# Moving late expert products, value projections and small copies around a top-four selection, with fewer fills

## The chip, the cores and the metric

One Trainium2 chip, all 8 cores, one launch. Every core runs the same program on its own rotation of the inputs and writes its own 2 of the 16 output samples; the cores exchange nothing. The metric is the device time in microseconds (us) of the slowest core. Engines: TensorE (PE in the profile), VectorE (DVE), ScalarE (ACT), GpSimd (POOL) and SyncE (SP).

## The reference, cut to what matters

Two transformer layers on x of 16 samples x 100 rows x 256 columns, with a context of 16 x 361 x 192. Each sublayer adds `tanh(gate)` times its output.

```
x = x + tanh(g_xattn[0]) * xattn0(layernorm(x), ctx)      # 16 heads, then a two-layer MLP
x = x + tanh(g_ffn[0])   * keyed_experts(layernorm(x))    # below
x = x + tanh(g_xattn[1]) * xattn1(layernorm(x), ctx)      # 8 heads of 64
x = x + tanh(g_ffn[1])   * linear_experts(layernorm(x))   # below

keyed_experts:
  q = batch-normalised hidden @ Wq                        # statistics over all samples
  s0, s1 = cosine of q's halves with 32 keys each, 8 heads
  top 4 of s0, top 4 of s1; their 16 sums, softmax over them; idx picks rows of the experts
  out = sum up[idx] * gelu(down[idx] . hidden) * w

linear_experts (on a sample):  out = sum over e of  (x @ w1[e]) @ w2[e]
```

The last sublayer has no non-linearity between `w1` and `w2`, so the kernel builds one 256 x 256 matrix `prod = sum over e of w1[e] @ w2[e]` on every core, over the launch's 16 slices of the experts' hidden units, and multiplies by it once at the end.

## The kernel before, in words

The program is written engine by engine in explicit order, and semaphores alone tie the engines together. There is no scheduler: the order of calls in the blocks `act`, `dve` and `pe` is the order in which each engine works.

Stage 1, up to about 337 us, is a loop over all 16 samples (every core needs the batch statistics of all of them): layer 0's attention and MLP. The matrix `prod` grows beside it: three slices early, ten as `expert_product` at particular steps (L1610), and the last three (`LATE`) after the loop, as six *late halves* (`late_half`, L2035 to L2043): four f32 matrix products of 128x256 each for one half `mo` of the rows, collected in PSUM banks 3 and 4. DVE adds the two banks to `prod` at L1457, and the first transposes of attention 1 (L1931), which use the same banks, wait for that (`late_added`).

Stage 2 is the keyed experts for the core's own two samples, m = 0 and 1. PE computes the key scores and norms (`key_scores`: L2053, L2058, L2061) from the queries `qn`, which ACT makes (L958 for m = 0) and whose squares DVE makes (L1309). DVE selects: `largest` (L1323), `mark` (L1333), `keep`, `softmax`, `cross` (L1358), `halve` (L1372), `weigh` (L1380, writes `gw`). PE transposes `gw` (`put_gates`, L1863), ACT copies it (`gT`, L909), PE multiplies (`put_ffn`, L1870), DVE adds the result (`after_ffn`, L1385) and normalises (L1014, writes `xl`). PE transposes that (`put_x3`), ACT copies it (`xT`, L909), and `head_queries` (L1906) starts attention 1.

Beside the selection PE fills its time with `own_products`, the keys and values of attention 1 for the core's own samples: fourteen uses, of which 4 to 6 and 11 to 13 are values (L1598, five instructions each) and 7 to 10 keys of the second sample (L1595, five each). ACT drains them from PSUM (L763, L765).

Stage 3 is attention 1 in eight heads for each of the two samples: scores (L1920), row maxima on DVE (L1423), exponentials on ACT (L915), transposes (L1931), copies (L922), products with the values (L1941). The second sample's gates, expert output and queries are woven into the first sample's heads.

`fill(n, bank)` issues n products of the identity with itself (L273) whose result nobody reads.

An f32 product is one instruction in the program's order and two records in the trace (three instructions of L2039 are x6 there); the products of L1595 and L1598 are one record each.

Of the kernel before, what the change touches and what calls it, by code (L numbers as in the profile page):

```python
# [24 lines left out]
B, S, D = 16, 100, 256  # L25
# [6 lines left out]
H1, D1 = 8, 64  # L32
# [10 lines left out]
def program(nc, x, ctxT, g_xattn, g_ffn, Wq0, bq0, Wk0, bk0, Wv0, bv0, W1, b1, W2, b2, Wqf, bqf, gamma, beta,  # L43
            key0, key1, downT, wqfT, up, Wq1, Wk1, Wv1, Wo1, bo1, w1T, w2, out):
    with ExitStack() as stack:
# [8 lines left out]
        def bank(n, *dims, parts=128, dt=F32):  # L54

            size = 1
            for d in dims:
                size *= d
            ap = psum[0:parts, n, 0:size] if dt == F32 else psum[0:parts, n, :].bitcast(dt)[:, 0:size]
            if len(dims) == 1:  # L60
                return ap
            names = " ".join("abc"[:len(dims)])
            return ap.rearrange(f"p ({names}) -> p {names}", **{n: d for n, d in zip("abc", dims)})
# [301 lines left out]
        with nc.Block() as block:  # L365
# [333 lines left out]
            def _(act):  # L699
# [57 lines left out]
                def drain_own(*uses):  # L757

                    for n in uses:
                        i, kind, c = OWN[n]  # L760
                        act.wait_ge(own_full, n + 1)
                        if kind == "K":
                            nc.scalar.activation(kT1(i, c), bank(OWN_BANK[n], M), ACT.Copy).then_inc(own_free, 1)  # L763
                        else:
                            nc.scalar.activation(v1(i)[0:MSIZE[c], c, :, :], bank(OWN_BANK[n], H1, D1, parts=MSIZE[c]),  # L765
                                                 ACT.Identity).then_inc(own_free, 1)
# [139 lines left out]
                def drain(m, name, dst, src):  # L906

                    act.wait_ge(f_full[m], f3(name) + 1)
                    nc.scalar.activation(dst, src, ACT.Copy).then_inc(f_free[m], 1)  # L909

                def exponential(b, h):

                    k, n = a3(f"s{h}", b)
                    act.wait_ge(negmax_ready, H1 * b + h + 1)
                    nc.scalar.activation(p1[:, h % 4, :], bank(k, M, parts=S), ACT.Exp, bias=negmax[:, h:h + 1],  # L915
                                         accum_out=den1[b][:, h:h + 1]).then_inc(a_free[k], 1)
# [7 lines left out]
                def weigh_exponentials(m):  # L924

                    act.wait_ge(cosine_ready, m + 1)
                    nc.scalar.activation(expo[:, m], cosine[:, m], ACT.Exp).then_inc(expo_ready, 1)
# [41 lines left out]
                weigh_exponentials(0)  # L969
                drain_scores(1)  # L970
                drain_own(7, 8, 9, 10, 11)
                weigh_exponentials(1)
                drain_own(12)
                drain(0, "gT", gT[:], bank(6, 2, S))
                drain_own(13)
                drain(0, "x3T", xT[:], bank(6, 2, S))
                act.wait_ge(a_full[0], 1)
                nc.scalar.activation(qz1[:], bank(0, 4, S), ACT.Copy, scale=D1 ** -0.5).then_inc(a_free[0], 1)
                for b in range(NB):
                    exponential(b, 0)  # L980
                    exponential(b, 1)
                    for h in range(H1):
                        drain_transposed(b, h)
                        if b >= 1 and h == 0:
                            drain(b - 1, "oT", oT[:], bank(5 + b, 4, S))
                        if h + 2 < H1:
                            exponential(b, h + 2)
                        if b + 1 < NB:
                            if h == 2:
                                drain(b + 1, "gT", gT[:], bank(7 + b, 2, S))  # L990
                            if h == 5:
                                drain(b + 1, "x3T", xT[:], bank(7 + b, 2, S))
                        if b >= 1 and h == 6:
                            drain(b - 1, "x4T", xT2[:], bank(5 + b, 2, S))
                drain(NB - 1, "oT", oT[:, 0:2], bank(5 + NB, 4, S)[:, 0:2])
# [5 lines left out]
            def _(dve):  # L1001
# [417 lines left out]
                def row_maxima(b, *heads):  # L1419
                    for h in heads:  # L1420
                        k, n = a3(f"s{h}", b)
                        dve.wait_ge(a_full[k], n + 1)
                        nc.vector.tensor_reduce(negmax[:, h:h + 1], bank(k, M, parts=S), AX.X, ALU.max,  # L1423
                                                negate=True).then_inc(negmax_ready, 1)
# [27 lines left out]
                keep(1)  # L1452
                softmax(1)
                cross(1, 0, 1)
                dve.wait_ge(late_full, len(LATE))
                for mo in range(2):
                    nc.vector.tensor_tensor(prod[:, mo, :], bank(3 + mo, D), prod[:, mo, :], ALU.add).then_inc(late_added, 1)  # L1457
                row_maxima(0, 0, 1)
                halve(1, 4)
                row_maxima(0, 2)  # L1460
                halve(1, 2, 1)
# [20 lines left out]
            def _(pe):  # L1482
# [440 lines left out]
                def transposed(b, h):  # L1923
                    k, n = t3(h, b)
                    if n == 0:
                        pe.wait_ge(late_added, 2)
                    need(pe, t_free[k], n)
                    sk, sn = a3(f"s{h}", b)
                    pe.wait_ge(a_free[sk], sn + 1)
                    for mc in range(3):  # L1930
                        last = nc.tensor.transpose(bank(3 + k, 3, S, parts=MSIZE[2])[:, mc, :], p1[:, h % 4, MSTART[mc]:MSTART[mc] + MSIZE[2]], ident[0:S, 0:S])  # L1931
                    last.then_inc(t_full[k], 1)
# [99 lines left out]
                nc.tensor.matmul(psum[:, 5, 16:20], samedim[:], spreads, start=True, stop=True).then_inc(summed, 1)  # L2032
                own_products(4, 5)

                def late_half(e, mo, last_half, first=0, end=4):  # L2035

                    pe.wait_ge(e_loaded[e % SLOTS], 32 * (e // SLOTS) + 32)
                    for k in range(first, end):
                        last = nc.tensor.matmul(bank(3 + mo, D), e1[:, e % SLOTS, k, 128 * mo:128 * mo + 128], e2[:, e % SLOTS, k, :],  # L2039
                                                start=e == LATE[0] and k == 0, stop=e == LATE[-1] and k == 3)  # L2040
                    if last_half:
                        last.then_inc(late_full, 1)

                pe.wait_ge(own_free, 4)
                late_half(LATE[0], 0, False, 0, 3)

                def key_scores(m):

# [15 lines left out]
                key_scores(0)  # L2064
                own_products(6)
                pe.wait_ge(own_free, 5)
                late_half(LATE[0], 0, False, 3)
                late_half(LATE[0], 1, True)
                key_scores(1)
                own_products(7, 8, 9, 10)  # L2070
                late_half(LATE[1], 0, False)
                own_products(11, 12)
                late_half(LATE[1], 1, True)
                put_gates(0)
                own_products(13)
                pe.wait_ge(weights_loaded, 3 * 16)
                put_ffn(0)
                late_half(LATE[2], 0, False)
                late_half(LATE[2], 1, True)
                put_x3(0)  # L2080
                pe.wait_ge(n2_ready, NB)
                fill(2, 5)
                head_queries(0)
                fill(6, 5)
                pe.wait_ge(own_free, 14)
                for b in range(NB):
                    if b == 0:
                        head_scores(0, 0)
                        fill(8, 5)
                    for h in range(H1):  # L2090
                        if h % 2 == 0 and h + 2 < H1:
                            head_scores(b, h + 2)
                        transposed(b, h)
                        if b >= 1 and h == 0:
                            put_o(b - 1)
                        if h >= 1:
                            attend(b, h - 1)
                        if b >= 1:
                            if h == 1:
                                put_y(b - 1)  # L2100
                            if h == 5:
                                put_x4(b - 1)
                            if h == 7:
                                put_out(b - 1)
                        if b + 1 < NB:
                            if h == 2:
                                put_gates(b + 1)
                            if h == 3:
                                put_ffn(b + 1)
                            if h == 5:  # L2110
                                put_x3(b + 1)
                            if h == 6:
                                head_queries(b + 1)
                    if b + 1 < NB:
                        head_scores(b + 1, 0)
                    if b == NB - 1:
                        pe.wait_ge(pv_free, NB)
                        put_transposed(b, "oT", o, 2)
                    attend(b, H1 - 1)
                    if b + 1 < NB:  # L2120
                        fill(4, 0)
# [56 lines left out]
```

## Time and profile before

| | us |
|---|---|
| median of 3 runs (lowest, highest) | 425.67 (425.35, 428.9) |
| the profiled execution's own time | 426.54 |
| its span on the slowest core (core 5) | 424.8 |
| its spans on the other cores | 420.2 to 424.0 |

The span runs from the first to the last instruction of one core. Every time of a row further down counts from the start of core 5's span. PE is busy for 400.2 us of it, DVE for 305.5, ACT for 214.9 and POOL for 125.3. From 357 us on the order of work in the code can be followed instruction by instruction in the trace.

### The profile page before, as it was taken

The numbers are of one execution on the slowest core, as the hardware profiler recorded it, in microseconds if no ns is written. First come the engines' busy times: TensorE is split into PE (matmuls) and PEld (weight loads), VectorE is DVE, ScalarE is ACT, GpSimd is POOL, SyncE is SP. The second block draws the span as 40 slices with busy tenths as digits, with TensorE's granted clock in tenths as the row PEclk, the third lists the DMA queues.
The fourth block names the chain that finished last, engine by engine and source line by source line (L and its number), as shares of the span: only waits on it lengthen the run. The fifth ranks groups of instructions, "written<-read, shape, count | busy, mean of one in ns | idle before, by whom it ended". The sixth has DMA issues, their size and how long they took to land.

```text
span 424.8 us, 10426 instructions; the slowest of 8 cores (420.2 to 424.8 us)
## 1 busy us (share of the span) xinstructions
PE 400.2 (94%) x4101; PEld 344.9 (81%) x4101; DVE 305.5 (72%) x664; ACT 214.9 (51%) x475; POOL 125.3 (29%) x203
## 2 busy tenths in 40 slices
PE   7699999999989998899999998999989999999996
PEld 6578788889878897789887987888778888887785
DVE  5888786878778787578788877878662445987442
ACT  5435473836465564546383646646354453525360
POOL 6324243314223144304142325403010211520100
PEclk9999999999999999899999999999999999999999
DMA  7997997778775969667746958687670700000000
GB/s 184 308 242 188 251 268 171 205 169 210 179 189 145 228 161 199 178 138 209 169 133 139 271 128 240 177 242 212 155 260 2 220 5 2 0 2 1 2 2 19
DMA packets 44280, 65.87 MB, mean 155 GB/s; under 512 B 6904, under 2 KB 38856, under 8 KB 44232
## 3 DMA queue, kind: packets, MB, share of 16 engines
q1 hardware_dynamic: 43400, 64.58, 58.3%
q8 instruction: 33, 0.54, 0.6%
q10 hardware_dynamic: 832, 0.63, 0.5%
q14 instruction: 15, 0.12, 0.1%
HBM read 40.64 MB, written 6.76 MB: 112 GB/s over the span
## 4 chain that ended last, share of the span: by engine, by line
PE 83%; DVE 6%; ACT 4%; issue 3%; DMA 1%; POOL 1%; SPq 1%; DVEq 0%
PE psum L1489 12%; PE psum L1576 8%; PE psum L1610 8%; PE psum L1558 8%; PE psum L1729 7%; PE psum L1739 6%; PE psum L1537 5%; PE psum L1621 3%; PE psum L2039 2%; PE psum L1519 2%; DVE mx L1040 2%; ACT prob L754 2%; PE psum L1712 2%; PE psum L1598 2%; PE psum L1941 2%
## 5 line engine op out<-in xcount | busy, mean ns | idle before, releaser
L1040 DVE TENSOR_REDUCE mx<-psum 100x4 f32<-100x1444 f32 (+1 forms) x72 | 106.7, 1492 | 19.9 <-PE psum L1537 18.6
L754 ACT ACTIVATE prob<-psum 120x800 f32<-120x800 f32 (+1 forms) x96 | 78.3, 843 | 32.1 <-PE psum L1558 31.6
L1558 PE MATMUL psum<-qstack,kstack 128*122 128x200 f32 x384 | 58.1, 286 | 1.0 <-ACT prob L754 0.8
L1558 PEld LDWEIGHTS psum<-qstack,kstack 128*122 128x122 f32 x384 | 49.4, 186 | 4.7 <-ACT prob L754 2.1
L1489 PE MATMUL psum<-wctx,cparts 128*122 128x256 f32 x240 | 39.2, 294 | 1.6 <-DVE wctx L263 1.4
L1610 PE MATMUL psum<-e 128*128 128x256 f32 x160 | 38.6, 384 | 0.0
L1489 PE MATMUL psum<-cparts,wctx 128*128 128x362 f32 x160 | 34.3, 343 | 2.5 <-issue 1.6
L1576 PE MATMUL psum<-prob,v 120*32 120x100 f32 (+1 forms) x1536 | 36.5, 250 | 0.1
L1576 PEld LDWEIGHTS psum<-prob,v 120*32 120x32 f32 (+1 forms) x1536 | 33.1, 109 | 3.1 <-issue 3.0
L1489 PEld LDWEIGHTS psum<-wctx,cparts 128*122 128x122 f32 x240 | 31.5, 184 | 4.2 <-issue 1.8
L832 ACT ACTIVATE hT<-psum,b1s 128x100 f32<-128x100 f32 x60 | 15.8, 346 | 36.8 <-PE psum L1729 36.8
L588 POOL TENSOR_TENSOR qm<-qT,pairmask 128x400 f32<-128x400 f32 x16 | 13.6, 852 | 64.2 <-DVE qT L1029 64.1
L1610 PEld LDWEIGHTS psum<-e 128*128 128x128 f32 x160 | 28.9, 190 | 3.9 <-issue 0.8
L1537 PE MATMUL psum<-khi,qparts 32*100 32x362 f32 x256 | 26.4, 400 | 5.8 <-ACT prob L754 3.5
L245 POOL TENSOR_TENSOR cparts<-ctx,cparts 128x362 fp32r<-128x362 f32 x16 | 15.4, 964 | 55.4 <-ACT cparts L240 55.4
L1739 PE MATMUL psum<-w2s,hT 128*100 128x256 f32 x120 | 30.2, 397 | 0.8 <-ACT hT L832 0.8
L1729 PE MATMUL psum<-oT,w1s 128*128 128x100 f32 x240 | 30.4, 280 | 0.5 <-ACT oT L825 0.5
L1729 PEld LDWEIGHTS psum<-oT,w1s 128*128 128x128 f32 x240 | 27.9, 191 | 3.1 <-issue 2.5
L1489 PEld LDWEIGHTS psum<-cparts,wctx 128*128 128x128 f32 x160 | 25.8, 189 | 5.4 <-issue 4.2
L1052 DVE TENSOR_TENSOR qstack<-psum,partmask 32x1600 fp32r<-32x1600 bf16 x16 | 29.3, 1830 | 0.5
L595 POOL TENSOR_TENSOR qparts<-qm,qparts 128x400 fp32r<-128x400 f32 x16 | 16.8, 1053 | 39.1 <-ACT qparts L740 39.1
L747 ACT ACTIVATE v<-psum 120x256 f32<-120x256 f32 (+1 forms) x48 | 18.4, 384 | 16.3 <-PE psum L1489 16.2
(273 smaller groups left out, 737.8 us busy)
## 6 DMA issues: line engine op xcount, KB each, us to landing
kstack<-khi SPq DMA_DIRECT2D x128, 90.5 KB, 3.3
qstack<-qout SPq DMA_DIRECT2D x48, 200.0 KB, 4.1
e<-in_w1T SPq DMA_DIRECT2D x16, 512.0 KB, 5.8
e<-in_w SPq DMA_DIRECT2D x16, 512.0 KB, 7.5
qout<-qparts SPq DMA_DIRECT2D x16, 400.0 KB, 3.4
kstack<-klo SPq DMA_DIRECT2D x64, 90.5 KB, 3.3
ctx<-in_ctxT SPq DMA_DIRECT2D x15, 361.0 KB, 4.5
xs<-in_x SPq DMA_DIRECT2D x6, 200.0 KB
```

The costliest lines, as they stand in the source:

```text
L595: nc.gpsimd.tensor_tensor(qlo[:, b % 2], qm[:], qhi[:, b % 2].bitcast(F32), ALU.subtract).then_inc(q_lo, 1)
L747: nc.scalar.activation(v0[0:MSIZE[mc], b % 3, mc, :, 0:D0], bank(bk, H0, D0, parts=MSIZE[mc]), ACT.Identity).then_inc(ring_free[bk], 1)
L754: nc.scalar.activation(prob[0:MSIZE[mc], mc, 8 * h:8 * h + 8, :].rearrange("p (g j) s -> p g (j s)", g=2), psum[0:MSIZE[mc], 2 * h:2 * h + ...
L1040: nc.vector.reduce_max(mx[:, 4 * q + 2 * c + a:4 * (q + heads):4], psum[0:S, q:q + heads, 0:M], AX.X).then_inc(quad_free, 1)
L1052: nc.vector.tensor_tensor(qstack[96:128, b % 2, :, :, :, :].rearrange("p q c a s -> p (q c a) s"), mpart[96:128].unsqueeze(1).broadcast_to ...
L1489: last = nc.tensor.matmul(dst(bk), lhs, rhs, start=j == 0, stop=j == len(pairs) - 1)
L1537: nc.tensor.matmul(bank(q, MP, parts=S), qhi[rows, b % 2, c, a, :], khi[rows, b % 2, c, :], start=True, stop=True).then_inc(quad_full, 1)
L1558: last = nc.tensor.matmul(bank(2 * h + q // 2, 4 * S, parts=MWIDE)[:, 2 * S * (q % 2):2 * S * (q % 2) + 2 * S], kstack[:, b % 2, h, q, chu ...
L1576: last = nc.tensor.matmul(psum[32 * j:32 * j + 32, 6, g * S:(g + 1) * S], v0[0:MSIZE[mc], b % 3, mc, 4 * g + j, :], prob[0:MSIZE[mc], mc, ...
L1610: last = nc.tensor.matmul(bank(bk, D), e1[:, e % SLOTS, k, 128 * mo:128 * mo + 128], e2[:, e % SLOTS, k, :], start=k == 0, stop=k == 3)
L1729: last = nc.tensor.matmul(bank(7, 4, S)[:, mo, :], w1s[:, k, 128 * mo:128 * mo + 128], oT[:, k, :], start=k == 0, stop=k == 1)
L1739: last = nc.tensor.matmul(bank(7, D, parts=S), hT[:, k, :], w2s[:, k, :], start=k == 0, stop=k == 3)
```

## The change

On PE: three instructions of the first late half stood ahead of `key_scores(0)`; they now stand with the rest of that half behind `own_products(6)`. `own_products(12)` goes behind `put_gates(0)` and `own_products(13)` behind `put_x3(0)`. The second half of `LATE[1]` goes behind `put_ffn(0)`, and the second half of `LATE[2]` between the first and the second pair of head scores. The fills there were 2, 6 and 8 and are now 2 and 2. Each half now signals `late_full` by itself, and a transpose waits for the bank that it uses alone.

On DVE: the maxima of heads 0 and 1 stand ahead of the two additions to `prod`. On ACT: the copy `gT` goes ahead of the drain of value 12, and `x3T` ahead of that of value 13; the second sample's `gT` and `x3T` copies each go ahead of one exponential.

```diff
@@ ACT
                 drain_own(7, 8, 9, 10, 11)
+                drain(0, "gT", gT[:], bank(6, 2, S))
+                drain_own(12)
                 weigh_exponentials(1)
-                drain_own(12)
-                drain(0, "gT", gT[:], bank(6, 2, S))
+                drain(0, "x3T", xT[:], bank(6, 2, S))
                 drain_own(13)
-                drain(0, "x3T", xT[:], bank(6, 2, S))
...
-                        if h + 2 < H1:
-                            exponential(b, h + 2)
                         if b + 1 < NB:
                             if h == 2:
                                 drain(b + 1, "gT", gT[:], bank(7 + b, 2, S))
                             if h == 5:
                                 drain(b + 1, "x3T", xT[:], bank(7 + b, 2, S))
+                        if h + 2 < H1:
+                            exponential(b, h + 2)
@@ DVE
                 cross(1, 0, 1)
-                dve.wait_ge(late_full, len(LATE))
+                row_maxima(0, 0, 1)
                 for mo in range(2):
+                    dve.wait_ge(late_full, mo + 1)
                     nc.vector.tensor_tensor(prod[:, mo, :], bank(3 + mo, D), prod[:, mo, :], ALU.add).then_inc(late_added, 1)
-                row_maxima(0, 0, 1)
@@ PE
                     if n == 0:
-                        pe.wait_ge(late_added, 2)
+                        pe.wait_ge(late_added, k + 1)
...
-                def late_half(e, mo, last_half, first=0, end=4):
+                def late_half(e, mo):
...
-                    if last_half:
+                    if e == LATE[-1]:
                         last.then_inc(late_full, 1)
-
-                pe.wait_ge(own_free, 4)
-                late_half(LATE[0], 0, False, 0, 3)
...
                 own_products(6)
                 pe.wait_ge(own_free, 5)
-                late_half(LATE[0], 0, False, 3)
-                late_half(LATE[0], 1, True)
+                late_half(LATE[0], 0)
+                late_half(LATE[0], 1)
                 key_scores(1)
                 own_products(7, 8, 9, 10)
-                late_half(LATE[1], 0, False)
-                own_products(11, 12)
-                late_half(LATE[1], 1, True)
+                late_half(LATE[1], 0)
+                own_products(11)
                 put_gates(0)
-                own_products(13)
+                own_products(12)
                 pe.wait_ge(weights_loaded, 3 * 16)
                 put_ffn(0)
-                late_half(LATE[2], 0, False)
-                late_half(LATE[2], 1, True)
+                late_half(LATE[1], 1)
+                late_half(LATE[2], 0)
                 put_x3(0)
                 pe.wait_ge(n2_ready, NB)
+                own_products(13)
+                head_queries(0)
                 fill(2, 5)
-                head_queries(0)
-                fill(6, 5)
                 pe.wait_ge(own_free, 14)
                 for b in range(NB):
                     if b == 0:
                         head_scores(0, 0)
-                        fill(8, 5)
+                        late_half(LATE[-1], 1)
+                        fill(2, 5)
```

PE's order where the key scores of the first sample begin, before. The three rows after the late ones are `key_scores(0)`.

```order
L1598 MATMUL psum<-wctx,cparts 122x512 x10
L2039 MATMUL psum<-e 128x256 x3
L2053 MATMUL psum<-wq,qn 100x128 x2
L2058 MATMUL psum<-ones,qsq 100x4 x4
L2061 MATMUL psum<-wq,qn 100x128 x2
L1598 MATMUL psum<-wctx,cparts 122x512 x5
L2039 MATMUL psum<-e 128x256 x5
```

The same place now (the lines of `key_scores` are 2050, 2055 and 2058).

```order
L1598 MATMUL psum<-wctx,cparts 122x512 x10
L2050 MATMUL psum<-wq,qn 100x128 x2
L2055 MATMUL psum<-ones,qsq 100x4 x4
L2058 MATMUL psum<-wq,qn 100x128 x2
L1598 MATMUL psum<-wctx,cparts 122x512 x5
L2039 MATMUL psum<-e 128x256 x8
```

Three late instructions left the place ahead of the scores; all eight now stand behind value 6.

PE from the transpose of `xl` to the second pair of head scores, as a difference.

```order
 L1863 MATMUL psum<-ident,xl 128x100 x2
+L1598 MATMUL psum<-wctx,cparts 122x512 x5
+L1906 MATMUL psum<-xT,wq 128x100 x8
 L273 MATMUL psum<-ident 128x128 x2
-L1906 MATMUL psum<-xT,wq 128x100 x8
-L273 MATMUL psum<-ident 128x128 x6
 L1920 MATMUL psum<-prob,w1s 100x361 x2
-L273 MATMUL psum<-ident 128x128 x8
+L2039 MATMUL psum<-e 128x256 x4
+L273 MATMUL psum<-ident 128x128 x2
 L1920 MATMUL psum<-prob,w1s 100x361 x2
```

Value 13 stands ahead of the queries, whose fills moved behind them; a late half and two fills stand between the pairs of scores, where eight fills stood.

ACT beside it, as a difference; the three L765 are the values 11, 12 and 13.

```order
 L765 ACTIVATE v<-psum 120x512
+L909 ACTIVATE gT<-psum 128x200
+L765 ACTIVATE v<-psum 120x512
 L927 ACTIVATE xs<-xs 100x512
-L765 ACTIVATE v<-psum 120x512
-L909 ACTIVATE gT<-psum 128x200
+L909 ACTIVATE xT<-psum 128x200
 L765 ACTIVATE v<-psum 121x512
-L909 ACTIVATE xT<-psum 128x200
```

Both copies moved ahead of one value's drain, as their products moved on PE.

## Rows read from the trace of the kernel before

**Rows 1.** Page, busy time: us, share of the span, instructions

```profile
PE 400.2 (94%) x4101; PEld 344.9 (81%) x4101; DVE 305.5 (72%) x664; ACT 214.9 (51%) x475; POOL 125.3 (29%) x203
```

**Rows 2.** Spans of the cores, the fastest and the slowest

```profile
core 4: 420.2 us, clock 1.000
core 5: 424.8 us, clock 0.996
```

**Rows 3.** Chain of waits of core 5: start, us on it, engine, line

```profile
357.53 1.29 PE psum L2039 x6
...
359.26 0.62 PE psum L2058 x8
...
360.40 1.17 PE psum L1598 x5
...
363.73 0.53 PE psum L2053 x4
...
365.51 3.32 PE psum L1595 x20
...
376.90 3.45 PE psum L2039 x16
...
380.53 0.47 PE psum L273 x4
381.00 1.99 PE psum L1906 x16
382.99 1.36 PE psum L273 x12
384.35 0.78 PE psum L1920 x4
385.13 1.98 PE psum L273 x16
```

**Rows 4.** Timeline of DVE, core 5: start, us, line, operation [idle before <-releaser]

```profile
357.58 0.58 DVE L1309 TENSOR_TENSOR qsq<-qn 128x400 f32<-128x400 f32 x1 [0.55 <-ACT qn L958]
...
366.38 0.16 DVE L1314 TENSOR_SCALAR xs<-psum 100x16 f32<-100x16 f32 x1
...
372.75 0.43 DVE L1380 TENSOR_TENSOR gw<-wt,hidden 100x256 f32<-100x256 f32 x1
...
376.94 0.48 DVE L1385 SCALAR_TENSOR_TENSOR xs<-psum,tgate,xs 100x256 f32<-100x256 f32 x1 [0.55 <-PE psum L1870]
...
379.32 0.41 DVE L1014 TENSOR_SCALAR xl<-xs,mv,rstd 100x256 f32<-100x256 f32 x1
...
384.64 0.74 DVE L1457 TENSOR_TENSOR prod<-psum,prod 128x256 f32<-128x256 f32 x2
385.30 0.96 DVE L1423 TENSOR_REDUCE xs<-psum 100x1 f32<-100x361 f32 x2
386.18 1.21 DVE L1372 TENSOR_TENSOR prob<-prob 100x1024 f32<-100x1024 f32 x1
...
393.35 0.48 DVE L1385 SCALAR_TENSOR_TENSOR xs<-psum,tgate,xs 100x256 f32<-100x256 f32 x1 [1.92 <-PE psum L1870]
```

**Rows 5.** Timeline of ACT, core 5

```profile
356.83 0.72 ACT L958 ACTIVATE qn<-qall,small 128x400 f32<-128x400 f32 x1 [2.33 <-DVE small L1302]
...
396.90 0.33 ACT L909 ACTIVATE xT<-psum 128x200 f32<-128x200 f32 x1
```

**Rows 6.** Timeline of PE, core 5

```profile
395.92 0.39 PE L1863 MATMUL psum<-ident,xl 100*128 100x100 f32 x2
...
397.37 2.00 PE L1906 MATMUL psum<-xT,wq 128*128 128x100 f32 x16 [0.23 <-ACT xT L909]
```

**Rows 7.** Busy time by stretch, core 5: stretch, length, PE, PEld, DVE, ACT, POOL, PEclk, DMA

```profile
170.00:172.00 2.00, 0.62 (x6) 0.47 (x3) 1.66 (x1) 1.26 (x5) 0.66 (x1) 1.00 1.02 253
174.00:176.00 2.00, 2.00 (x7) 1.37 (x5) 0.56 (x3) 0.00 (x0) 0.00 (x0) 0.50 0.94 292
390.00:397.40 7.40, 7.17 (x62) 5.59 (x58) 3.75 (x12) 5.07 (x17) 1.47 (x3) 1.00 0.00 1
```

More of the change, by code:

```diff
@@ L2033, in _ @@
                 own_products(4, 5)
-                def late_half(e, mo, last_half, first=0, end=4):
+                def late_half(e, mo):
                     pe.wait_ge(e_loaded[e % SLOTS], 32 * (e // SLOTS) + 32)
-                    for k in range(first, end):
+                    for k in range(4):
                         last = nc.tensor.matmul(bank(3 + mo, D), e1[:, e % SLOTS, k, 128 * mo:128 * mo + 128], e2[:, e % SLOTS, k, :],
                                                 start=e == LATE[0] and k == 0, stop=e == LATE[-1] and k == 3)
-                    if last_half:
+                    if e == LATE[-1]:
                         last.then_inc(late_full, 1)
-                pe.wait_ge(own_free, 4)
-                late_half(LATE[0], 0, False, 0, 3)
                 def key_scores(m):
```

## The prediction

> **What bounds the kernel now.** The page's busy times come first: PE works for 94% of the span, the others far less [rows 1], so a change counts if it shortens PE's stream or a wait of PE's. Next are the cores. The fastest and the slowest lie 4.6 us apart [rows 2], but this change begins at 357 us of core 5's span, and from there on all cores run the same instructions; what parts them happened before, so the change should move them all alike. The chain of waits then shows what holds the end [rows 3]: from 357 to 397 us it is almost all PE, yet three of its pieces are fills, 0.47 + 1.36 + 1.98 = 3.81 us. A fill is no work. It stands where PE would otherwise idle, so PE in that stretch is not the bound; something that it waits for is. The timeline of DVE shows what: from the first key scores to the first row maxima DVE runs the selection with scarcely a gap, and what idle time there is has PE as its releaser (0.55 us before 376.94, 1.92 us before 393.35) [rows 4]. So I follow DVE to the first maxima, and PE behind them.
>
> **The change, part by part.** All times are of core 5.
>
> *Late instructions out of the way of the first key scores.* Three late instructions take 1.29 us and end at 358.82 [rows 3]. The queries were ready at 356.83 + 0.72 = 357.55 [rows 5] and their squares at 357.58 + 0.58 = 358.16 [rows 4]. The scores now start at about 357.6, and the norms, which stood at 359.26 [rows 3], wait for the squares: 358.2. All that the selection hangs on comes 1.05 us earlier. The removed instructions return behind value 6. That costs the second sample's scores: value 6 ends at 359.35 + 1.17, two whole halves take 3.45 (the x16 row), so `key_scores(1)` starts at 363.97 instead of 363.73 and ends its norms 1.3 us later, at about 365.25. DVE asks for them at 366.38 - 1.05 = 365.33 [rows 3, 4]. It fits, by 0.1 us; if it doesn't, the gain of 1.05 shrinks by what is missing, no more than 0.25.
>
> *Value 12 behind the gates, value 13 and a late half behind the expert output.* `gw` ends at 372.75 + 0.43 - 1.05 = 372.13 [rows 4]. PE arrives there at 363.97 + 1.78 (the second sample's scores, 365.51 - 363.73) + 3.32 + 1.73 + 1.17 = 371.97 [rows 3], so it now waits some 0.2 us. Then 0.2 for the transposes, 1.17 for value 12 (under which ACT copies `gT`) and 0.9 for the expert output (four records at the 0.216 us of a late record) put its end at 374.5. DVE reaches the addition after the first eight replacements: it came there at 376.94 - 0.55 = 376.39 [rows 4], now at 375.34. The output is there, so the 0.55 us of idle time go. DVE gains 1.05 + 0.55 = 1.6 us. On ACT value 12 comes before the second exponential of the cosines, which has 4 us until DVE wants it; I cost that at nothing.
>
> *Queries of head 0 and the fills.* PE's stream from 374.5: two late halves to 377.95; `xl` is ready at 379.32 + 0.41 - 1.6 = 378.15 [rows 4], so PE waits 0.25; transposes 0.2, value 13 1.17, queries 1.99: 381.55. ACT scales the queries (0.5, taken between its copy's 0.33 and its affine pass's 0.72 [rows 5]) under a fill of 0.47, and the first scores take 0.78: ready at 382.95 [rows 3]. DVE is free of `cross` at 384.64 - 1.6 = 383.05 and now takes the maxima at once, where the two additions and 385.30 - 384.64 = 0.66 us stood first [rows 4]. **The first maxima start 2.25 us earlier**, at 383.05. PE is ready 0.1 us before that; here the two engines meet.
>
> *The late half between the score pairs.* PE: 382.95 + 1.73 + 0.47 of fills = 385.15 for the second pair, against 385.13 + 1.98 = 387.11 [rows 3]: 1.95 us earlier. The two exponentials that it needs move with the maxima, and run beside the late half. DVE pays: its second addition waits for the half that ends at about 384.7, some 0.4 us of idle time, and the halving that started at 386.18 starts at 385.15 [rows 4], only 1.05 us earlier. It ends at 386.35, 0.45 us after the second pair of scores is ready. This delays head 2's maximum but not PE, which first has the transposes of heads 0 and 1 and a product. Bounds: nothing of it reaches PE, or all 0.45.
>
> *The copies before exponentials.* For the second sample DVE idled 1.92 us until the expert output [rows 4], so that comes with PE, 2 us earlier; for this ACT's exponential of head 4 waits for a copy, 0.33 us, with slack against scores 6 and 7. The transposes of `xl` were at 395.92 and landed at 396.31, but ACT copied them from 396.90 on, behind an exponential, and PE idled 0.23 us before the queries [rows 5, 6]. Now the copy goes first. PE comes at 397.37 - 0.23 - 2.0 = 395.15 and finds it done. **Queries of the second sample start 2.2 to 2.4 us earlier.** From 397.37 on nothing is changed, and all inputs shift together: the remaining 27.4 us of the span stay.
>
> *Fewer fills.* Twelve instructions less, 3.81 - 0.94 = 2.87 us of PE; not a gain beside the others but what makes room for them. Sixteen fills were cover: 1.73 us of late work and value 13 now take their place. What if the cover were too thin? At the full clock the trace shows the stretch from 390 to 397.4, with no fill in it and many transposes, PE busy for 7.17 of 7.40 us [rows 7]. In the changed stretch my gaps are 0.2, 0.25 and 0.1 us, shorter still. I cost the clock at nothing.
>
> The Trainium skill ("TensorE: Matmul & The Clock Gate", Part 4: PE-mode transpose) says that a transpose does not count as engine activity as a product does. By that rule the stretch above should have lost its full clock; the row disagrees with it here.
>
> **Sum.** 2.3 us off the profiled execution's 426.54 gives 424.2. The median of the runs, 425.67, lies 0.87 under that execution, so the expected median is 423.4. Ends of the sum: least 1.05 (only the first step carries through), most 2.87.
>
> **The rivals.**
> *DVE sets the pace after the first scores.* The halving chain gained only 1.05 us and head 2's maximum at most 1.6. If PE turns out to hang on head 2's and 3's exponentials from there on, the end gains about 1.3: 424.4. For it: DVE has no slack at the second addition. Against: before the change head 2's maximum waited for PE, and PE has two transposes and a product to do first. 0.20.
> *PE alone is the bound.* The chain is nearly all PE, and if the gaps I put at 0.2 us do not open, the end gains all 2.87: 422.8. Against: `gw` stands on DVE's chain, which does not shrink with PE's. 0.14.
> *The clock falls; slower.* Fills are what PE does while it waits. On core 5 PE was busy 0.62 of 2 us from 170 on, and from 174 to 176 the granted clock was 0.50, 1.2 GHz instead of 2.4 [rows 7]. At that level PE's stream takes twice its time, so a stretch of t us at 1.2 GHz costs t/2; it decides from t = 4.6 us on, between 378 and 400. If it costs what parts core 5 from core 4, 4.6 us [rows 2], the median is 423.4 + 4.6 = 428.0. The skill's rule on transposes would bring just this. Against: the full clock at 390 to 397.4, and no gap of mine is like that one. 0.04.
> *The change does nothing* because each step is eaten by a wait that the rows don't show: 425.7. 0.04.
>
> **Numbers.** The forecast gets 0.58. With 0.9 us for the scatter between executions (that of the profiled one to the median), it runs from 422.5 to 424.3 by itself; with the rivals of 422.8 and 424.4 and the same scatter the range is 421.8 to 425.4. About 1% is what a measurement of this kernel can tell from no change, and 1% is 4.3 us. No case gains that much; only scatter could bring it: 0.04. Slower by over 1% would take a clock lost for over 13 us: 0.02. Within 1%: 0.94.
>
> **What would show it.** In the changed kernel: the first key norms 1 us earlier, or less if the squares were not the wait; no idle time on DVE before the first expert output; late additions behind the first maxima, with about 0.4 us idle before the second; PE's second pair of scores 2 us earlier, its second queries 2.2 to 2.4 us earlier with the `xT` copy ahead of an exponential; from there to the end 27.4 us as before. Wrong would be: PE waiting more than 0.3 us at the gates or before the transposes of head 0, idle time before the products of heads 1 to 3, or a granted clock under 1 after 357 us.

## The result and the profile after

The changed kernel takes 423.63 us (median of 20 runs, 422.83 to 428.22), the kernel before 425.70 (20 runs, 424.64 to 428.9). The ratio is 0.9957 with a 95% interval of 0.9940 to 0.9975: 1.8 us less, between 1.1 and 2.5. The medians by themselves differ by 2.1 us. The forecast was 423.4 within 421.8 to 425.4. Some executions run slow, with the cores of one die at a lower clock (442.81 to 480.07 us in the runs below); medians, ratios and intervals leave them out.

In the profiled execution core 3 is the slowest; the fastest and the slowest core are:

```profile
core 0: 418.3 us, clock 0.999
core 3: 421.6 us, clock 1.000
```

Spans of single cores, as [rows 2] has them, can't show 2 us. A finer measure can. Both kernels do the same up to DVE's sum over the batch's queries (L1279), which starts at 351.63 us on core 5 before and at 350.33 on core 3 after. The **tail** is the time from there to the core's last instruction: 73.12 us before (median of the eight cores, 73.06 to 73.17) and 71.18 after (71.07 to 71.27). It is a core's span less the start of L1279 on that core, and since spans are given to 0.1 us, a tail is good to 0.05 us. The change is worth **1.94 us**, about the same on every core, and what else differs between two executions happened ahead of L1279.

DVE of the changed kernel, core 3 (start, us, line, operation, idle time before it and its releaser):

```profile
350.33 0.58 DVE L1279 TENSOR_REDUCE small<-psum 128x4 f32<-128x404 f32 x1 [0.53 <-PE psum L2021]
...
357.82 0.17 DVE L1314 TENSOR_SCALAR xs<-psum 100x16 f32<-100x16 f32 x1 [0.96 <-PE psum L2055]
...
370.65 0.43 DVE L1380 TENSOR_TENSOR gw<-wt,hidden 100x256 f32<-100x256 f32 x1
...
374.20 0.48 DVE L1385 SCALAR_TENSOR_TENSOR xs<-psum,tgate,xs 100x256 f32<-100x256 f32 x1
...
381.91 0.97 DVE L1423 TENSOR_REDUCE xs<-psum 100x1 f32<-100x361 f32 x2
382.81 0.42 DVE L1458 TENSOR_TENSOR prod<-psum,prod 128x256 f32<-128x256 f32 x1
383.87 0.42 DVE L1458 TENSOR_TENSOR prod<-psum,prod 128x256 f32<-128x256 f32 x1 [0.65 <-PE psum L2039]
384.22 1.22 DVE L1372 TENSOR_TENSOR prob<-prob 100x1024 f32<-100x1024 f32 x1
385.35 0.53 DVE L1423 TENSOR_REDUCE xs<-psum 100x1 f32<-100x361 f32 x1
```

The 0.55 us of idle time ahead of the expert output [rows 4] are gone, the maxima stand ahead of the additions, and the second addition waits 0.65 us for its late half. The chain of waits of the same core (start, us on it; `issue` is time in which the engine waited for nothing that the profile shows):

```profile
356.40 0.65 PE psum L2050 x4
357.05 0.73 PE psum L2055 x8
...
370.71 0.47 issue
371.18 0.36 PE psum L1863 x2
...
381.06 0.85 PE psum L1920 x4
381.91 1.93 PE psum L2039 x8
383.84 0.44 PE psum L273 x4
384.28 0.78 PE psum L1920 x4
...
394.30 1.82 PE psum L1906 x16
```

The fills of [rows 3] have shrunk from 3.81 us, and a late half stands where the largest of them stood. PE waits 0.47 us at the gates. Set against the kernel before, each time counted from the core's L1279, in us:

| event | before | after | earlier | predicted |
|---|---|---|---|---|
| key norms on DVE | 8.29 | 7.49 | 0.80 | 1.05 |
| gw starts | 21.12 | 20.32 | 0.80 | 1.05 |
| first expert output added | 25.31 | 23.87 | 1.44 | 1.6 |
| first maxima | 33.67 | 31.58 | 2.09 | 2.25 |
| DVE's first halving of sample 1 | 34.55 | 33.89 | 0.66 | 1.05 |
| PE's second pair of scores | 35.42 | 33.88 | 1.54 | 1.95 |
| second sample's queries | 45.74 | 43.80 | 1.94 | 2.2 to 2.4 |
| end of the core | 73.12 | 71.18 | 1.94 | 2.3 |

From the second sample's queries to the end it is 27.38 us in both, as the prediction has it.

### The profile page after: what moved, and what is told of

It is laid out like the page before. It is cut to its first block, busy times and chain, and to the rows that moved or that the text cites. A ratio compares the mean times of both kernels' runs of the same rounds, so it can differ in the third digit from the quotient of the medians.

```text
span 421.6 us, 10378 instructions; the slowest of 8 cores (418.3 to 421.6 us)
## 1 busy us (share of the span) xinstructions
PE 396.2 (94%) x4077; PEld 341.3 (81%) x4077; DVE 305.8 (73%) x664; ACT 214.9 (51%) x475; POOL 125.3 (30%) x203
## 4 chain that ended last, share of the span: by engine, by line
PE 76%; SPq 7%; DVE 5%; ACT 4%; DMA 3%; issue 3%; POOL 1%; DVEq 0%; ACTq 0%
PE psum L1489 11%; PE psum L1610 9%; PE psum L1558 8%; PE psum L1576 7%; PE psum L1729 7%; PE psum L1739 6%; PE psum L1537 5%; PE psum L2039 3%; SPq L400 2%; DMA e<-in_w 2%; PE psum L1941 2%; ACT prob L754 2%; PE psum L1519 2%; DVE mx L1040 2%; PE psum L1712 2%
## 5 line engine op out<-in xcount | busy, mean ns | idle before, releaser
L1739 PE MATMUL psum<-w2s,hT 128*100 128x256 f32 x120 | 28.6, 381 | 0.8 <-ACT hT L832 0.8
```

Of the source, the lines that this page charges most:

```text
L1739: last = nc.tensor.matmul(bank(7, D, parts=S), hT[:, k, :], w2s[:, k, :], start=k == 0, stop=k == 3)
```

## The experiments

Every kernel does the whole work. Where no interval is given there was a single execution, and the tail is what is read. Its length agrees within 0.2 us between the cores of a run wherever they keep their clock, and the change run once more gave 71.17 (below). The time of a single execution says little: the run with a third fill took 427.10 us, since its core 7 reached L1279 only at 354.14 us after 13.65 us at 1.2 GHz near its start, and its tail is like that of the others.

**The first step alone** on the kernel before.

```diff
-                pe.wait_ge(own_free, 4)
-                late_half(LATE[0], 0, False, 0, 3)
...
-                late_half(LATE[0], 0, False, 3)
+                late_half(LATE[0], 0, False)
```

> The kernel before with one edit: the three late instructions no longer stand ahead of the first key scores. Tail means the time from DVE's sum over the queries (L1279) to the core's last instruction; it is 73.1 us before and 71.2 in the changed kernel. Theory: before, PE's stream from there to the first maxima has no gap, so an earlier start of the selection alone brings nothing. gw 0.8 us earlier, the expert output and the first maxima where they were, tail 73.1 to 73.5 (PE now waits for the queries and loses about 0.3 there). Rival, the selection's chain alone sets the pace: maxima 0.8 us earlier, tail 72.3.

Norms at 7.49 and gw at 20.32, exactly as in the changed kernel; tail 73.29, 0.17 us longer. The idle time before the expert output shows where the gain went; DVE of this run, core 5:

```profile
371.74 0.43 DVE L1380 TENSOR_TENSOR gw<-wt,hidden 100x256 f32<-100x256 f32 x1
...
376.93 0.48 DVE L1385 SCALAR_TENSOR_TENSOR xs<-psum,tgate,xs 100x256 f32<-100x256 f32 x1 [1.54 <-PE psum L1870]
```

0.55 us of waiting became 1.54. The selection ran ahead of PE's stream, which was no shorter. In the kernel before, the step by itself is worth nothing.

**The same step taken out of the changed kernel.**

```diff
+                pe.wait_ge(own_free, 4)
+                late_half(LATE[0], 0, 0, 3)
...
-                late_half(LATE[0], 0)
+                late_half(LATE[0], 0, 3)
```

> The changed kernel with the three late instructions put back ahead of the first key scores. Theory: with the fills gone, what DVE does sets the pace in the changed kernel, so now the start of the selection counts: everything from the norms to the first maxima 0.8 us later (norms 8.3, maxima 32.4 after L1279 against 31.6), tail 71.9 to 72.0 against 71.2. Rival, PE's stream sets the pace as in the kernel before: tail 71.2 or less.

Norms 8.30, maxima 32.40, tail 71.97: 0.79 us lost, to the hundredth what the norms lost. PE arrives at the gates on time and waits for DVE; PE of this run, core 3:

```profile
371.02 0.36 PE L1863 MATMUL psum<-ident,gw 100*128 100x100 f32 x2 [1.56 <-issue]
```

So one and the same move is worth -0.17 us in one kernel and +0.79 in the other. Up to the gates the changed kernel and that of the first experiment differ on PE in value 12 and one late half alone, 1.17 + 1.73 us of work that went behind them. That makes PE the engine that waits there. No run makes these moves and nothing else, so what they give by themselves to the end is not shown.

The 1.56 us without work cost no clock: on all eight cores PE stood idle there in one piece, between stretches in which it was busy, and from L1279 to PE's last product every core kept 2.4 GHz.

**The fills alone** on the kernel before; a second run repeated it, five executions in rounds with the kernel before.

```diff
-                fill(2, 5)
                 head_queries(0)
-                fill(6, 5)
+                fill(2, 5)
...
                         head_scores(0, 0)
-                        fill(8, 5)
+                        fill(2, 5)
```

> The kernel before with only the fills changed: 2, 6 and 8 become 0, 2 and 2. Theory: the fills stood in a wait for DVE, which reaches the first maxima 33.67 us after L1279 whatever PE does. First maxima unchanged, PE's second pair of scores waits for the first exponentials and comes about 0.5 us earlier, tail 72.6 to 72.9, clock 1.00 in the stretch. Rival, PE alone is the bound: tail 73.1 - 2.9 = 70.2. Rival, the clock: granted clock under 1 in the stretch and a tail of more than 74.

> The kernel before with only the fills changed to 0, 2 and 2, once more and in rounds. In its first run PE stood idle for 1.43 us before the second pair of scores, and on three of eight cores the clock was at 1.2 GHz for some 8 to 10 us behind it; their tails were 3.3 to 4.2 us longer than the 72.7 of the others. Theory (the gap costs the clock on some cores in most executions, and the slowest core counts): median 426.5 to 428.5, slower than before although the work done in a full-clock tail is 0.4 us shorter; one to four cores with a fall behind the gap in the profile. Rival (the falls of the first run were chance): median 425.2, all tails 72.6 to 72.8.

The first run took 428.82 us against 425.88 of the kernel before. Five cores have a tail of 72.71, 0.4 us shorter as expected, with the first maxima at 33.67 as before and the second pair of scores 0.39 us earlier. The other three, cores 3, 4 and 7, have 75.96, 76.88 and 76.74. PE of core 4 in the first run, its gaps:

```profile
382.33 0.85 PE L1920 MATMUL psum<-prob,w1s 64*100 64x361 f32 x4 [0.21 <-ACT w1s L978]
383.11 0.71 PE L273 MATMUL psum<-ident 128*128 128x128 f32 x4
385.25 0.85 PE L1920 MATMUL psum<-prob,w1s 64*100 64x361 f32 x4 [1.43 <-ACT p L915]
...
388.16 1.53 PE L1920 MATMUL psum<-prob,w1s 64*100 64x361 f32 x4
```

The same four records take 0.85 us at 385.25 and 1.53 at 388.16. Busy time by stretch, the same core (stretch, length, PE, PEld, DVE, ACT, POOL, granted clock, DMA):

```profile
382.00:384.00 2.00, 1.61 (x10) 0.80 (x8) 2.00 (x5) 0.18 (x1) 0.00 (x0) 1.00 0.00 0
384.00:386.00 2.00, 0.75 (x4) 0.28 (x4) 2.00 (x3) 1.20 (x4) 0.00 (x0) 1.00 0.00 0
386.00:388.00 2.00, 1.81 (x14) 1.60 (x12) 1.86 (x4) 1.27 (x4) 0.00 (x0) 0.82 0.00 0
388.00:390.00 2.00, 2.00 (x8) 0.84 (x8) 0.92 (x4) 0.65 (x2) 0.00 (x0) 0.50 0.05 12
...
394.00:396.00 2.00, 2.00 (x7) 0.70 (x5) 0.78 (x3) 0.00 (x0) 0.00 (x0) 0.50 0.00 0
396.00:398.00 2.00, 2.00 (x13) 1.47 (x11) 1.55 (x6) 0.50 (x2) 0.96 (x3) 0.62 0.00 0
```

PE had been idle for 1.43 us in one piece, and for 0.52 and 0.21 us in the 4.7 us ahead of it. Then the clock stood at its lower level, 1.2 GHz, from about 387.3 to 397.5, and the tail grew by 4.2 us. Core 3 stood at that level for 6.8 us, which cost 3.2. Core 5 of this run had the same gaps and kept its clock; core 4 of the second run lost it. In rounds the kernel took 428.81 us (428.18 to 428.99) against 425.35: **ratio 1.0077, 1.0063 to 1.0090, slower**, and a little slower than the 426.5 to 428.5 expected. One core in eight was hit in that run's profile, and since the slowest core counts, one is enough. The profile was the mildest of the five executions. A core at 1.2 GHz for 10.2 of its 425 us comes to a granted clock of 0.988 over the span. In these five executions 21 of 40 cores stand at 0.992 or less, three to seven of them in each of the other four, against none of the 72 cores of the kernel before in the same rounds. The other four have no trace, so where in the span they lost it is not shown. The Trainium skill ("TensorE: Matmul & The Clock Gate", Part 1, "What's actually happening") has the clock follow how busy the engine has been of late; core 4's rows agree, and core 5's show that the same idleness doesn't always cost it.

**The maxima alone**, ahead of the additions in the kernel before.

```diff
                 cross(1, 0, 1)
+                row_maxima(0, 0, 1)
                 dve.wait_ge(late_full, len(LATE))
...
-                row_maxima(0, 0, 1)
```

> The kernel before with only the first two maxima ahead of DVE's late additions. Theory: maxima 0.66 us earlier, but the eight fills hold PE's second pair of scores where it was, 35.4 us after L1279: tail 73.1. Rival, the exponentials set the pace: tail 72.4.

Tail 73.11, as the theory had it. Its other number missed: the maxima came 0.14 us earlier (33.53 against 33.67), not 0.66, since the first scores themselves were only just done.

```profile
384.81 0.97 DVE L1423 TENSOR_REDUCE xs<-psum 100x1 f32<-100x361 f32 x2 [0.45 <-PE psum L1920]
```

That is core 5 of this run: DVE now waits for PE there.

**Maxima and fills together**, the two diffs above.

> The kernel before with both: maxima first, and fills of 0, 2 and 2. Theory: each edit frees what the other needs, so together they gain more than the sum of the two alone: second pair of scores 1.2 us earlier, tail 72.0 to 72.4 (head 2's maximum, behind the halving, may hold back up to 0.7 of it). Rival, they only add: tail as in the run with fewer fills.

Tail 72.22, second pair of scores at 34.36, 1.06 us earlier. The two gain 0.90 us together, and 0.41 and 0.01 apart: each edit frees what the other needs. PE's longest gap was 0.77 us, and all eight cores kept their clock.

**The second sample's copies** behind the exponentials again, in the changed kernel (the last hunk on ACT undone).

> The changed kernel with the second sample's gT and xT copies behind the exponentials again. Theory: PE waits for the xT copy before the second queries; they start 0.2 to 0.35 us later (44.0 to 44.15 after L1279 against 43.8), tail 71.4 to 71.5. Rival, the copies were hidden anyway: tail 71.2.

Queries at 44.20, tail 71.59: 0.40 us lost, a little over the expected 0.2 to 0.35. PE, core 3 of this run:

```profile
397.16 2.00 PE L1906 MATMUL psum<-xT,wq 128*128 128x100 f32 x16 [0.24 <-ACT xT L909]
```

The wait of [rows 6] is back. It is 0.24 us of the 0.40. The other 0.16 is overlap: in the changed kernel, where nothing waits, the queries' first record starts 0.16 us before the product ahead of it ends. PE, core 3 of the changed kernel:

```profile
393.64 0.66 PE L1941 MATMUL psum<-v,pT 120*100 120x64 f32 x6
394.14 1.98 PE L1906 MATMUL psum<-xT,wq 128*128 128x100 f32 x16
```

**No fills** in the changed kernel (both `fill(2, 5)` deleted).

> The changed kernel without the two pairs of fills. Theory of the work: PE's second pair of scores 0.4 us earlier, but head 2's maximum still stands behind DVE's halving, so tail 70.8 to 71.2. Theory of the clock: the one gap of PE grows to 0.7 us, half of the 1.43 us after which three of eight cores fell to 1.2 GHz in the run with fewer fills alone; no core falls. Rival: a core falls after 378 us and its tail is 3 us or more longer.

The second pair of scores came 0.45 us earlier (33.43), the second queries at 43.78 against 43.80, tail 71.12. The 0.45 us are gone one step on; PE, core 5:

```profile
378.57 0.85 PE L1920 MATMUL psum<-prob,w1s 64*100 64x361 f32 x4 [0.69 <-ACT w1s L978]
...
384.22 0.85 PE L1920 MATMUL psum<-prob,w1s 64*100 64x361 f32 x4 [0.34 <-ACT p L915]
```

PE now waits 0.34 us for head 2's exponential, and the third pair of scores starts 36.38 us after L1279, against 36.41 in the changed kernel, where PE comes to it straight from its products. So in the changed kernel PE and head 2's maximum, behind DVE's halving, arrive together, and a PE stream shorter than that finds a wait. No core lost its clock in the tail before PE's last product.

**A third fill** between the queries and the first scores.

```diff
                 head_queries(0)
-                fill(2, 5)
+                fill(3, 5)
```

> The changed kernel with three fills instead of two between the queries and the first scores. Theory: a wait of PE costs some 0.2 us beyond its idle time, since the products behind it start on an empty pipeline; with the 0.21 us of idle time filled, the late half behind the scores takes 1.73 instead of 1.93 us and the second pair of scores starts 0.1 to 0.2 us earlier, tail 71.0 to 71.1. Rival, there is no such cost: a fill more than fits delays PE, tail 71.2 to 71.4.

Neither came true: the tail is 71.21 and every event where it was, to 0.02 us. The fill fitted into PE's 0.21 us of idle time, and the late half behind the scores took 1.93 us as before. What makes products behind the scores slow is not the idle time ahead of them.

**The last half split**, its first instruction in the place of the fills.

```diff
                 own_products(13)
                 head_queries(0)
-                fill(2, 5)
+                late_half(LATE[-1], 1, 0, 1)
...
                         head_scores(0, 0)
-                        late_half(LATE[-1], 1)
-                        fill(2, 5)
+                        late_half(LATE[-1], 1, 1)
```

> The changed kernel with the last late half split: its first instruction takes the place of the two fills between queries and scores, the other three stand behind the first scores, with no fill behind them. Theory (after those scores DVE's halving and head 2's maximum set the pace, PE is 0.1 us behind them): the half ends 0.45 us earlier, DVE's second addition waits 0.2 instead of 0.65 us, head 2's maximum and all behind it 0.4 to 0.45 us earlier: tail 70.7 to 70.8 against 71.2, ratio to the changed kernel 0.999. Rival, something else holds the exponential of head 2 (as in the run without fills, which gained nothing): tail 71.1 to 71.2.

**And head 2's maximum ahead of the halving**, on top of it.

```diff
-                halve(1, 4)
                 row_maxima(0, 2)
+                halve(1, 4)
```

> The run with the split half, and head 2's maximum ahead of the halving of width 4 on DVE. Theory: that maximum comes with its scores, 33.8 instead of 35.0 us after L1279, and the scores of heads 4 and 5 up to 0.5 us earlier than in the run with the split half; tail 70.2 to 70.5, as long as the second sample's gw, 0.5 us later, is there for PE. Rival, gw becomes the wait: tail as in the run with the split half or longer.

> The changed kernel once more, on the chip and in the rounds of the two above, as their measure. Both theories: ratio to the kernel before 0.9955, tail 71.2, no core under the full clock after 355 us.

Split: tail 70.73, 0.44 us under the changed kernel in the same rounds (71.17), as expected. DVE's second addition waits less, core 2:

```profile
384.90 0.42 DVE L1458 TENSOR_TENSOR prod<-psum,prod 128x256 f32<-128x256 f32 x1 [0.22 <-PE psum L2039]
```

With the maximum first the tail is 70.98, not the 70.2 to 70.5 of the theory: 0.25 us given back, and the rival was right. PE of core 2 waits for the second sample's `gw`, which the split run's PE doesn't:

```profile
389.62 0.36 PE L1863 MATMUL psum<-ident,gw 100*128 100x100 f32 x2 [0.44 <-issue]
```

The times can't part them. Medians are 423.07 (split), 423.64 (maximum first) and 423.38 (changed), ratios to before 0.9943 (0.9917 to 0.9969), 0.9955 (0.9935 to 0.9975) and 0.9942 (0.9920 to 0.9964). That the split kernel beats both is shown by its tail, not by its time; each tail comes from one profiled execution of eight cores.

## Why the prediction was right, and where its steps were not

The total was forecast at 2.3 us, and the tail gave 1.94, the runs 1.8 (2.1 by the medians). The measured median lies within 0.2 us of the forecast, which is closer than the steps deserve: the sum was 0.36 us too large. Step by step:

*Late instructions out of the way: right in kind, 0.25 us too large.* I let the scores start when the queries were ready and the norms when the squares were, and kept the old duration. The chain after shows 0.14 us between the end of the queries (355.53 + 0.73) and PE, 0.18 us between the squares' end (356.29 + 0.58) and the norms, and the norms at 0.73 us instead of 0.62. The wait that began here where there was none had a price of its own, and I had taken it at zero. The two kernels with only this step changed add what the prediction did not say: the step pays only where PE is made to wait for the selection.

*Values and late half behind the gates: right.* The idle 0.55 us went, and the first expert output came 1.44 us earlier. PE came to the gates at 372.0 of the old scale as worked out. It waited 0.47 us and not 0.2, since gw was the same 0.25 us late. By my own test (over 0.3) that reading was wrong.

*First maxima: right, with those 0.25 us missing in part* (2.09 for 2.25).

*The late half between the scores: mis-sized.* The half takes 1.93 us in the chain and not 1.73, and the second addition waits 0.65 and not 0.4. **With the first step's miss this is why the second pair of scores gained 1.54 us and not 1.95**, and why the halving gained 0.66 and not 1.05.

I also wrote that head 2's maximum comes late but that PE doesn't feel it. In the changed kernel that holds, with 0.03 us to spare. PE from the second to the third pair of scores, core 5 before and core 3 after:

```profile
387.05 0.85 PE L1920 MATMUL psum<-prob,w1s 64*100 64x361 f32 x4
...
389.57 0.85 PE L1920 MATMUL psum<-prob,w1s 64*100 64x361 f32 x4
```

```profile
384.21 0.85 PE L1920 MATMUL psum<-prob,w1s 64*100 64x361 f32 x4
...
386.74 0.85 PE L1920 MATMUL psum<-prob,w1s 64*100 64x361 f32 x4
```

It takes 2.52 and 2.53 us, with no wait ahead of the third pair. The run without fills shows what I had not said: with PE 0.45 us earlier at the second scores it waits for head 2's exponential, and the second queries gain nothing. **So the first rival, which had 0.20, names the next bound, and not one that took anything from this change**: its 1.3 us did not come about, and the second queries gained 1.94.

*Copies first: right in kind, too small.* I had 0.23 us, the idle time in the row, and left out the 0.16 us by which records overlap where PE doesn't wait; 0.40 measured. These 0.17 us more make up for a part of what the steps ahead lacked, so the total is nearer than the second pair of scores.

*Fewer fills: free in the change, as said, but for a reason that I priced badly.* That late work takes their place was named as the cover. The rival in which the clock falls had a chance of 0.04, a price of 4.6 us, and against it stood "no gap of mine is like that one". In the change no core's clock fell between 355 and 416 us, in either profile; the falls from 417 us on come behind PE's last product, as they do before. But the change's own fills edit, without the rest, is that rival: 4.2 us on a core it hits, and 1.0077 for the kernel. That the price comes near is luck, since 4.6 was the spread between the cores and had nothing to do with this stretch. The full clock from 390 to 397.4 us also says little about transposes: they are 19 of the 62 records there (L1863, L1931), and products are the rest. PE alone as the bound (2.87 us) is ruled out in the kernel before by the 0.41 us that the fills edit gave on cores at full clock, and in the changed one by the 0.47 us that PE waits at the gates.

What is left open is why the late half behind the scores takes 0.2 us longer. The run with a third fill excludes the idle time ahead. It isn't new with the change either: the sixteen fill records behind the same scores took 1.98 us before, where twelve ahead of them took 1.36 [rows 3], which would make 1.81. So the rows had this cost, and the prediction passed over it. In the change's trace the weight loads stand idle for 0.53 us between the scores' and the half's, but no run varied that.

## What to carry to other kernels

A chain of waits that runs along one engine for 40 us can still be paced by another: look for fills and other work that nobody waits for, and ask which engine they wait for. Price edits together, since the same move was worth -0.17 us with PE's stream full and 0.79 with a gap in it. Here fills could go where work took their place or where the wait behind them shrank too, while taken out by themselves they cost the clock on many cores. And time from the last common instruction shows tenths of a microsecond that medians of a whole run don't.

## What the runs showed that I had not expected

Idle pieces of 0.52, 0.21 and 1.43 us within 6.1 us, with PE busy for 0.75 of 2 us around the last, were followed by 7 to 10 us at 1.2 GHz on three cores of eight in one profile and on one in another; the others, with the same rows up to there, kept 2.4 GHz. In the executions of that kernel beside the second profile it is 21 of 40 cores with a lowered clock. The length of the longest piece doesn't decide it alone: 0.77 us with the same 0.52 ahead cost none of eight cores their clock, and neither did 1.56 us between busy stretches. What separates these cases is open, and each of the last two rests on one profile. A kernel on eight cores pays for the unluckiest of them: a tail 0.4 us shorter at full clock came out as 3.5 us more time.
